# A token-mixing tower: the mixer's step reordered on four engines and its 32 steps written out

**Profiler page.** One profiled execution on the slowest core, in us unless ns is written; L12 is line 12 of the kernel. 1 busy time (PEld: TensorE's weight loads), 2 busy tenths in 40 slices (PEclk: granted clock), 3 DMA queues, 4 the chain that ended last, 5 costly groups with the idle time before them and its releaser, 6 DMA issues. The chain is left out here.

```text
span 2058.7 us, 36471 instructions
## 1 busy us (share of the span) xinstructions
PE 1576.1 (77%) x10371; PEld 1267.1 (62%) x10371; DVE 1316.2 (64%) x4076; ACT 839.7 (41%) x2062; POOL 953.9 (46%) x945
## 2 busy tenths in 40 slices
PE   2698888888888888888888888888739998886000
PEld 1476677776677676677676777676627776665000
DVE  4477777777777777877778777777653333444222
ACT  1544554444554444554444455444215554443000
POOL 1224444455544455554455554445350004777676
PEclk8799988999999889999899899899859999999555
DMA  3432222322222322222322222222133435665333
GB/s 93 151 114 93 83 93 93 114 93 91 88 97 83 113 93 98 91 97 84 123 82 99 90 89 93 103 103 91 37 92 131 134 132 173 204 206 175 98 105 89
DMA packets 128042, 221.95 MB, mean 108 GB/s; under 512 B 20895, under 2 KB 84677, under 8 KB 123845
## 3 DMA queue, kind: packets, MB, share of 16 engines
q1 hardware_dynamic: 85509, 123.93, 17.4%
q0 software_dynamic: 30912, 76.07, 12.9%
q10 hardware_dynamic: 11520, 20.98, 2.7%
HBM read 160.29 MB, written 60.61 MB: 107 GB/s over the span
## 5 line engine op out<-in xcount | busy, mean ns | idle before, releaser
L1586 POOL TENSOR_SCALAR_AFFINE_SELECT decay<-decay 128x2048 f32<-128x2048 f32 x64 | 126.9, 2002 | 559.1 <-DMA decay<-stab_dram 559.1
L1641 POOL DMA_INDIRECT expert_rows<-slot_out,slot_idx x256 | 246.0, 961 | 276.9 <-issue 275.1
L725 PE MATMUL bank<-v,decay 128*128 128x132 f32 x2048 | 326.4, 311 | 1.1 <-DVE decay L987 0.5
L1425 ACT ACTIVATE decay<-decay,cols 128x128 f32<-128x128 f32 x1024 | 310.9, 387 | 0.0
L1598 POOL DMA_INDIRECT slot_in<-xn,slot_i x256 | 256.8, 1003 | 107.6 <-issue 77.0
L725 PEld LDWEIGHTS bank<-v,decay 128*128 128x128 f32 x2048 | 298.7, 221 | 5.4 <-DVE decay L987 2.7
L987 DVE TENSOR_TENSOR decay<-bank,decay 128x512 f32<-128x512 f32 x256 | 166.0, 685 | 38.5 <-PE bank L696 27.2
L671 PE MATMUL bank<-wvg,xm 128*128 128x272 f32 x512 | 135.9, 411 | 59.7 <-ACT xm L1399 59.7
L696 PE MATMUL bank<-qT,kT 32*128 32x128 f32 x2048 | 150.9, 305 | 39.7 <-DVE decay L987 38.0
L861 PE MATMUL bank<-tile_xT,w_now 128*128 128x512 f32 x320 | 158.7, 620 | 27.3 <-DVE tile_xT L1277 26.2
L1561 POOL DMA_INDIRECT x_rows<-table_x,x_idx x132 | 149.3, 1131 | 57.5 <-issue 55.9
(11 more groups left out here) (186 smaller groups left out, 2910.3 us busy)
## 6 DMA issues: line engine op xcount, KB each, us to landing
decay<-stab_dram SPq DMA_DIRECT2D x32, 2048.0 KB, 7.1
tile_rows<-slot_in SPq DMA_DIRECT2D x80, 256.0 KB
slot_out<-tile_out ACTq DMA_DIRECT2D x80, 256.0 KB, 2.0
h<-h_sb SPq DMA_DIRECT2D x32, 256.0 KB, 2.7
h_again<-h SPq DMA_DIRECT2D x32, 256.0 KB
out<-out_rows SPq DMA_DIRECT2D x32, 256.0 KB, 2.8
slot_in<-xn,slot_i POOLq DMA_INDIRECT x256, 2.2
expert_rows<-slot_out,slot_idx POOLq DMA_INDIRECT x256
```

Of the source, the lines that this page charges most:

```text
L725: last = T.matmul(o[:, k * HPK * E1:(k + 1) * HPK * E1], decay[st.g][:, b * NH + k * HPK + r, 0:L], v1[st.g][:, b, k, r, :, :].rearrange(" ...
L1425: last = A.activation(e, e, ACT.Exp, bias=cols[st.g][:, 0, b * NH + h:b * NH + h + 1])
L1586: Q.affine_select(out=m, in_=m, compare_op=ALU.is_ge, fill=MASKED, base=0, pattern=[[0, GH // 2], [1, L]], channel_multiplier=-1).then_inc ...
L1641: Q.indirect_dma_start(out=expert_rows[st.g][:, j, :], out_offset=None, in_=slot_out[0:rows, :], in_offset=bass.IndirectOffsetOnAxis(ap=sl ...
```

**Timings so far.**

| what | value |
|---|---|
| median of 3 runs | 2059.13 us (2048.16 to 2062.03) |
| profiled execution | 2060.5 us, span 2058.7 us, mean granted TensorE clock 0.873 |
| busy share of PE, DVE, ACT, POOL over the span | 77%, 64%, 41%, 46% |
| PE in four mixer stretches of 100 us from 650 us on | 85.85, 83.85, 88.21, 85.39 us busy; granted clock 0.90, 0.91, 0.90, 0.93 |
| one exponential of the decay weights (L1425), ACT | 387 ns, 32 per step |
| one scatter of xn rows (L1598), POOL | 1003 ns, 8 per step, with 77.0 us of issue time between all 256 |
| from issue of a scatter to its landing | 2.2 us |
| one power for the layer norm (L1592), POOL | 1059 ns |

**Computes.**

```python
h = pe[x]                                              # 8 x 2048 x 128
u, og = split(layernorm(h) @ W_up.T)                   # 256 + 256
xm = silu(causal_conv4(u) + conv_b)
q, k, v = xm @ Wq.T, xm @ Wk.T, xm @ Wv.T              # 8 heads of 32
I, F = log(sigmoid(xm @ W_ig.T + b_ig) + eps), log(sigmoid(xm @ W_fg.T + b_fg) + eps)
# per chunk and head, with B = cumsum(F) and m the running stabiliser:
D = exp(B_i - B_j + I_j - m_i), masked to j <= i
num = (q k^T * D) v + exp(B + m_prev - m) q C
C   = exp(g + m_prev - m_new) C + (k * exp(a - m_new))^T v
h   = h + ((num / den + skip * xm) * silu(og)) @ W_down.T
xn  = layernorm(h); logits = xn @ Wr.T + br            # top 2 of 8 experts
h   = h + sum over the two experts of prob * (gelu(xn @ W1[e] + b1[e]) @ W2[e] + b2[e])
```

**Modification.** On ACT the first two heads' exponentials of a step move to the end of the step before (one head's stood between the k copies and the silu); on POOL the power and the scatters come ahead of the gathers; on DVE `normalise_rows` comes right behind `weigh_k`, `decay_state` behind `gate_rows`, and `keep_factors` behind the first batch's sums; on PE `turn_factors` comes behind the first batch of attention and `turn_xn` behind the second. The first four heads' scores are weighed in one go ahead of `sigmoid_gates`. All 32 steps are written out for every engine.

```diff
--- before.py
+++ after.py
@@ -411,11 +411,8 @@
 
         def steps(slot, engine):
 
-            for peeled in (Step(0, 0), Step(0, 1), Step(1, 0), Step(1, 1), Step(2, 0)):
-                slot(peeled)
-            with engine.Fori(2, NC - 1) as c:
-                slot(Step(c, 1))
-                slot(Step(c + 1, 0))
+            for n in range(NSTEP - 1):
+                slot(Step(n // 2, n % 2))
             slot(LAST)
 
         def own_blocks(v):
@@ -450,9 +447,9 @@
             pair(Step(NT // 2 - 2, 0), Step(NT // 2 - 2, 1), Step(FIRST - 1, 0))
             pair(Step(NT // 2 - 1, 0), LAST_TILE, Step(FIRST - 1, 1))
 
-        EARLY = 1
-        MID = 3
-        LATE = 5
+        EARLY = 2
+        MID = 4
+        LATE = 6
 
         def is_last(st):
             return st is LAST
@@ -625,6 +622,8 @@
                         wait(pe_, state_kept, G, st.prev, G)
                     else:
                         wait(pe_, cols_kept, 1, st, 1)
+                        if st.prev.exists and st.prev.prev.exists:
+                            wait(pe_, xn_T_kept, 1, st.prev.prev.prev, 1)
                     for k in range(KT):
                         last = T.matmul(SC[at + m][:, :], w[:, k, m * P:(m + 1) * P], xm[st.g][:, k, :], start=k == 0, stop=k == KT - 1)
                     last.then_inc(qk_proj, 1)
@@ -711,8 +710,6 @@
                 wait_apart(pe_, (ident_ready, 1), (row_factors, 4 * st.n + 4))
                 if st.prev.exists:
                     wait(pe_, sd_ready, NH, st.prev, NH)
-                    if st.prev.prev.exists:
-                        wait(pe_, xn_T_kept, 1, st.prev.prev.prev, 1)
                 for j in range(5):
                     last = T.transpose(SC[3][:, j * GH:(j + 1) * GH], row_f[:, j, :], ident[0:GH, 0:GH])
                 last.then_inc(cols_T, 1)
@@ -751,9 +748,11 @@
                     wait(pe_, sd_ready, NH, st, NH)
                 own(1).then_inc(heads_out, 1)
 
-            def turn_xn(st):
+            def turn_xn(st, factors=None):
 
                 wait(pe_, xn_ready, 1, st, 1)
+                if factors is not None:
+                    wait(pe_, cols_kept, 1, factors, 1)
                 for b in range(G):
                     last = T.transpose(SC[3][:, b * L:(b + 1) * L], xn[st.g][:, b, :], ident[:, :])
                 last.then_inc(xn_T, 1)
@@ -800,14 +799,14 @@
                 if not is_last(st):
                     turn_gates(nx)
                 attend(st, 0)
-                if pp.exists:
-                    turn_xn(pp)
+                if not is_last(st):
+                    turn_factors(nx)
                 attend(st, 1)
                 if pp.exists:
+                    turn_xn(pp, None if is_last(st) else nx)
+                attend(st, 2)
+                if pp.exists:
                     route(pp)
-                attend(st, 2)
-                if not is_last(st):
-                    turn_factors(nx)
                 attend(st, 3)
 
             pe_.wait_ge(zeroed, 2)
@@ -1137,40 +1136,38 @@
                 if pv.exists:
                     gate_output(pv)
                 weigh_k(st)
+                if pp.exists:
+                    normalise_rows(pp)
                 if not is_last(st):
                     bias_gates(nx, (0, 1))
                 if ppp.exists:
                     choose(ppp)
-                decay_state(st)
                 if pv.exists:
                     add_residual(pv)
                 if not is_last(st):
                     bias_gates(nx, (2, 3))
-                weigh_scores(st, range(0, 2))
+                weigh_scores(st, range(0, 4))
                 if not is_last(st):
                     sigmoid_gates(nx)
-                weigh_scores(st, range(2, 4))
                 if ppp.exists:
                     place_rows(ppp)
                 weigh_scores(st, range(4, 8))
                 if not is_last(st):
                     gate_rows(nx)
+                decay_state(st)
                 sum_heads(st, 0)
-                if pp.exists:
-                    normalise_rows(pp)
+                if not is_last(st):
+                    keep_factors(nx)
                 if ppp.exists:
                     place_tokens(ppp)
                     probabilities(ppp)
                 sum_heads(st, 1)
                 if pv.exists:
                     row_moments(pv)
+                sum_heads(st, 2)
                 if pp.exists:
                     keep_logits(pp)
-                sum_heads(st, 2)
-                if pp.exists:
                     find_top(pp)
-                if not is_last(st):
-                    keep_factors(nx)
                 sum_heads(st, 3)
                 normalise(st)
 
@@ -1451,16 +1448,13 @@
                     begin_conv(nx)
                 keep_q(st)
                 keep_k(st)
-                started = st.n if isinstance(st.n, int) else 1
-                if started:
-                    exp_weights(st, range(0, EARLY))
                 if not is_last(st):
                     A.preload_act_table_set("silu_and_others")
                     silu_x(nx)
                     A.preload_act_table_set("natural_log_exp_and_others")
                 if not is_last(st):
                     keep_v(nx, (0, 1))
-                exp_weights(st, range(EARLY if started else 0, MID))
+                exp_weights(st, range(EARLY, MID))
                 if not is_last(st):
                     keep_v(nx, (2, 3))
                     exp_gates(nx)
@@ -1470,10 +1464,12 @@
                 if ppp.exists:
                     exp_top(ppp)
                 exp_weights(st, range(LATE, NH))
+                if not is_last(st):
+                    exp_rows(nx)
                 if pp.exists:
                     keep_xn(pp)
                 if not is_last(st):
-                    exp_rows(nx)
+                    exp_weights(nx, range(0, EARLY))
 
             first = Step(0, 0)
             begin_conv(first)
@@ -1483,6 +1479,7 @@
             exp_gates(first)
             log_gates(first)
             exp_rows(first)
+            exp_weights(first, range(0, EARLY))
             steps(slot, act)
             exp_top(LAST.prev.prev)
             for st in (LAST.prev, LAST):
@@ -1601,12 +1598,12 @@
             def slot(st):
                 pp = st.prev.prev if st.prev.exists else st.prev
                 ppp = pp.prev if pp.exists else pp
+                if pp.exists:
+                    scale_rows(pp)
+                if ppp.exists and ppp.prev.exists:
+                    scatter_rows(ppp.prev)
                 cut_po_idx(st)
                 gather_po(st)
-                if ppp.exists and ppp.prev.exists:
-                    scatter_rows(ppp.prev)
-                if pp.exists:
-                    scale_rows(pp)
                 if not is_last(st):
                     cut_x_idx(st.after)
                     gather_x(st.after)
```

**Estimate beforehand.** It took PE's waits, some 6 us of a 43.9 us step, as the bound; 1.2, 0.8 and 1.0 minus 0.4 gave 2.6 us a step, 31 times 81 us, so 1978 us, range 1938 to 2026.

**After the run.** Faster: a run takes 5.2% less time than it did.

The kernel after takes 1949.5 us (median of 4 runs, 1944.68 to 1954.26) against 2056.53 us before: ratio 0.9483, 95% interval 0.944 to 0.9525, so about 107 us less. The profiled execution took 1944.68 us, its span 1942.8 us.

The account below looks back on a forecast made before the run.

Parts of the forecast that it names:

- PE's waits as the measure: Mixer steps: PE is busy about 86% of the time, so its waits, some 6 us a step, are what counts.
- Nothing for the slower matmuls behind the wait: Behind PE's xn wait after the first attention batch: eight matmuls took 1.90 us instead of 1.07; no gain counted.
- 0.8 us for xn ahead of time: After the first attention batch: PE's 2.8 us wait for xn becomes about 2 us for row factors, gaining 0.8 us.
- 1.2 us for the earlier silu: PE's 1.72 us wait a step for the silu: four exponentials ahead on ACT, about 1.3 us, go; 1.2 us counted.
- The two heads done in the step before: ACT's exponentials: four, about 1.3 us, no longer stand ahead of the silu; counted only in the silu's 1.2 us.
- 1.0 us for the loop: Loop of two steps: DVE loses 2.1 us at each turn, so writing it out gains 1.0 us a step.
- Minus 0.4 us for the later sigmoid: Sigmoid and the logarithm behind it come two heads later and hold the last exponentials, costing 0.4 us a step.
- The limit of the scatters: Rewriting xn must wait for scatters two steps back, landing about 829.5 against 828 to 829 wanted; little gain beyond the sum.

**Why the time fell, and which steps of the prediction held.**

The main cause is the new order of the step. With the new order and the loop put back the kernel took 1958.96 us, 0.9534 of before; with the old order written out it took 2057.28 us, 1.0005 of before. A step fell from 43.9 to 40.0 us. Half of that is PE's idle time, 6.3 to 4.4 us a step; the other half is PE's busy time, 37.6 to 35.6 us for the same matmuls, as its granted clock rose from 0.91 to 0.96. Of the new order two parts were taken back one at a time: ACT's old order in the new kernel took 2015.04 us, and xn and the row factors late again 1997.6 us, against 1949.5. Not taken back alone were POOL's order and the four heads weighed in one go ahead of the sigmoid; what they are worth by themselves is open.

The prediction, 1978 us with a range from 1938 to 2026, had the direction and a range that holds the 1949.5 us, but its sum, 2.6 us a step where 3.9 were won, was made of terms of which several were off, in both directions. That they partly cancel is luck.

- **PE's waits as the measure.** It took the step to be bounded by PE's waits, some 6 us. They were 6.3 us, and they fell by 2.0. As far as it went this held; it left out that the clock of the matmuls behind a wait can change with it.
- **Nothing for the slower matmuls behind the wait.** This is the step that failed most. The prediction saw eight attention matmuls take 1.90 us behind the wait for xn (the normalised rows) instead of 1.07, and counted nothing "since a wait stays". The wait that stayed was shorter, 1.3 us on the average instead of 2.9. In the step looked at, the two groups of eight behind it took 1.17 and 1.06 us at a granted clock of 1.00, where they had taken 1.08 and 1.90 us at 0.65; over the whole steps from 400 to 1300 us the first eight behind it took 1.25 us on the average instead of 1.7. This place is a part of it; over the whole step PE's busy time fell by 2.0 us, about 60 us in 31 steps. In the eight kernels run PE's busy time rises from 35.6 to 37.7 us a step as the granted clock falls from 0.96 to 0.89, so the busy time goes with the clock. That the clock goes with the waits is argued: no run changed the clock by itself, and over the eight kernels it falls with PE's idle time only roughly (0.96 at 4.4 us a step, 0.93 at 4.7, 0.94 at 5.2, 0.89 at 5.6, 0.91 at 6.3).
- **0.8 us for xn ahead of time.** It expected a wait of about 2 us for the row factors in place of 2.8 us for xn. The wait in that place fell twice as far, from 2.9 to 1.3 us. With xn normalised late and the factors turned late again, and all else as after, the kernel took 1997.6 us, 48 us more than after: PE's idle time rose by 0.8 us a step, the predicted size, but as the balance of 1.7 us more in that place and less at the silu and the gates; PE's busy time rose by 1.0 us.
- **1.2 us for the earlier silu.** It expected that much less waiting of PE once four exponentials no longer stand ahead of the silu on ACT. Too much for what it named. PE's wait for the silu fell by 0.5 us (1.7 to 1.2), and a new one for the gates took 0.4 back. With one head's exponentials put back in front of the silu and two heads still done in the step before, the kernel took 1980.74 us, 0.9592 of before instead of 0.9483, so about 22 us.
- **The two heads done in the step before.** The prediction saw in them only the silu's delay. The row of exponentials between the k copies and the attention matters more: with the silu early but no head done ahead the kernel took 2047.41 us, 0.9934 of before. There sixteen exponentials of 4.76 us in all stood behind the gates' logarithm in the step looked at; PE waited for the last head 2.3 us a step and up to 3.3, and in that step it ran at half its clock behind the wait. With ACT's whole old order in the new kernel it took 2015.04 us. That the new order needs the two heads ahead because it also weighs four heads in front of the sigmoid, and so delays the logarithm, is a reading; no run tried the one without the other.
- **1.0 us for the loop.** Wrong. DVE did lose 2.1 us at every turn of two steps, but in the old order its time went into a longer wait for ACT ahead of the gates (39.6 to 58.4 us in 900 us), and PE's waits stayed. In the new order the loop costs about 10 us by the ratios (0.9534 against 0.9483, intervals that overlap), where 31 were counted, and 0.6 us a step in the two profiled executions.
- **Minus 0.4 us for the later sigmoid.** The cost came as named: in front of the attention's second half PE waits 0.4 us a step that it did not wait before, and ACT waits 1.1 us a step for the sigmoid ahead of its logarithm. What was not named is that PE's wait for the scores to be weighed fell from 1.1 to 0.3 us a step, with four heads weighed in one go, so that the sign of the two together is the other.
- **The limit of the scatters.** It expected xn to wait for the scattered rows to land. It does: DVE waits for landed scatters ahead of xn in nearly every step, 24.1 us in 22.5 steps, and the time fell below the sum all the same. Another limit stands beside it that was not named: ACT's exponentials for the next step wait for POOL's mask, and the next convolution stands behind them (DVE waits up to 1.6 us for it, 13 times in 900 us).

So the loop's gain that was counted came in part at best, and gains that were not counted, most of all the clock, came in its place.

**What to carry to other kernels.**

A wait of the matrix engine can have two prices: its own length, and the speed of the matmuls behind it. Read the granted clock of the stretch behind a wait before you count it, in more than one step: with xn late in the new order, one wait of 2.90 us was followed by a clock of 1.00, and one of 2.79 us by 0.52. What an engine loses at a loop's turn is worth its time only where that engine's lateness reaches the path: see first what it waits for next. When a block of work moves to an earlier place, ask not only what stood behind it at its old place but also where the row that it leaves now ends.

**What the runs showed of the hardware.**

The turn of a loop stood in DVE's row as 2.1 us without a releaser, at the head of a body of two long steps; with the steps written out that idle time was gone. The Trainium skill ("Runtime: NRT & Kernel Launch", Instruction fetch mechanics) says that a taken branch whose target lies outside the fetched window waits for a fetch, and takes this as one reason to write loops out. The trace agrees in so far as the stall comes and goes with the loop; that it is a fetch no run shows. Writing the loop out did not pay by itself: the old order written out took 1.0005 of before.

A tiny DVE operation can stand until POOL's mask, two instructions of 2.0 us, is done with the one that runs. After, in the timeline:

```profile
755.98 3.97 POOL L1583 TENSOR_SCALAR_AFFINE_SELECT decay<-decay 128x2048 f32<-128x2048 f32 x2 [12.73 <-DMA decay<-stab_dram]
...
756.82 0.19 DVE L1071 TENSOR_TENSOR logits<-bank,brb 128x32 f32<-128x32 f32 x1
...
758.14 1.85 DVE L1084 TENSOR_TENSOR below_top<-top_v 128x32 f32<-128x32 f32 x1
...
759.91 0.42 DVE L1019 TENSOR_TENSOR inter<-bank,cols 128x264 f32<-128x264 f32 x1
...
760.95 3.67 PE L628 MATMUL bank<-xm,wq 128*128 128x512 f32 x8 [1.38 <-DVE osum L1023]
```

The subtraction L1084 takes 0.17 us at its shortest and 1.95 at its longest; here it ends at 759.99 us, just behind the mask at 759.95, the sums come late, and PE waits 1.38 us for them. Each time that it took over 0.2 us in this trace, it ended within 0.1 us of the end of a mask instruction. The Trainium skill ("GPSIMD Engine Reference", Specifications) says that POOL's interfaces to SBUF are shared with DVE, and that DVE instructions in a 2-port perf mode or with two SBUF inputs contend for them; the trace agrees, L1084 having two such inputs. Before, the victim was L1061, 0.17 to 2.03 us, which ends with the mask in the same way but has one SBUF input; no run shows whether it ran in such a mode. L1071, of the same size as L1084 but with one of its inputs in PSUM, took 0.19 us beside the mask.
